# A fused retention and mixture-of-experts layer on 8 cores: group norm's scale in fewer steps, shared expert's up products by halves, other orders and PSUM banks

## The chip, the cores and the metric

The kernel runs on the 8 NeuronCores of one Trainium2 chip. Every core runs the same program on two of the 16 sequences, and no core waits for another. The time is device microseconds of the slowest core; the median of several runs is compared. The program is written instruction by instruction: each engine has its own list, and semaphores order the lists against each other.

## The reference, cut to what matters

```python
x = x + attn(layernorm(x))          # x: 16 sequences of 512 tokens, 128 channels
x = x + ffn(layernorm(x))

def attn(x):                        # retention, 16 heads of 8 channels, decay gamma per head
    q, k, v = x @ wq.T, x @ wk.T, x @ wv.T
    y = ((q k^T) * gamma ** (i - j) for i >= j) @ v
    mean, var = over all tokens and the channels of a head (group norm)
    y = (y - mean) * rsqrt(var + 1e-5) * gn_w + gn_b
    return y @ wo.T

def ffn(x):                         # 8 experts, the top 2 weighed, and one shared expert
    h = silu(x @ w1[e]);  routed = sum_e combine[e] * (h @ w2[e])
    shared = sigmoid(x @ shared_gate_w) * ((silu(x @ gate) * (x @ up)) @ shared_down)
    return routed + shared
```

## The kernel before, in words

**Names.** A core has sequences s = 0 and 1; a sequence has two halves h (or p) of 256 tokens, four tiles t of 128 tokens, and in the scores four groups g of four heads. PSUM is eight banks; `PSUM_PLAN` lists for each bank its uses in order, and `claim` on TensorE waits until the use ahead in that list is `freed`.

**Precision.** Projections and up products are made from rounded values and remainders: a matrix `w` is `w_hi + w_lo`, the input `x_hi + x_lo`, and hi·hi, hi·lo and lo·hi are added in PSUM (L1150 to L1152). ScalarE rounds (`x_high`, `wqkv_high`, `w1_high`, L534), VectorE takes the remainder (`x_low`, `wqkv_low`, L752); the remainder of w1 (1280 columns) is made on GpSimd by halves of 640 (`w1_low`, L458).

**Stages of one sequence.** Layer norm (`stats1`, `mean1`, `var1` on VectorE, the power -1/2 in `rstd1` on GpSimd, `norm1` on VectorE, L791); `transpose_x` (L1160); projections `project_qk_high` (L1171, L1173), `project_qk_low` (L1180), `project_kv`; q and k are scaled by the decay (`q_decay` L799, `keys_decay` L805, `tokens_decay` L821), `mask_q` makes a copy of q for each of four head positions (L575 on ScalarE, L446 on GpSimd, L812 on VectorE), `scores` (L1208), causal mask in `weigh_scores` (from PSUM on VectorE, L827; or copied by ScalarE in `raw_scores` and masked on GpSimd, L466), `state_sums` (L1224), `states`, `carried` (L1251), `values` (L1278). Then the group norm: `own_heads`, `gn_stat`, `gn_moment`, `gn_squares` (L876) on VectorE; `head_means` (L1288) averages over a head on TensorE; `gn_means`, `gn_variance`, `gn_epsilon`, the power in `rstd_gn` on GpSimd, `gn_affine` and `group_norm` (L611) on ScalarE; `output` (L1294), `residual`. The second layer norm follows (`stats2`, `mean2`, `var2` L914, `rstd2` L476, `norm2` L921), `transpose_x2` (L1301), `x2_high`, `x2_low`, `x2_whole`, `up_high` (L1319, L1320), `up_low` (L1326), `logits` (L1308), eight products `up`, the activations `silu` (L645), routing in 14 small steps `route`, and the products `down` (L1342), which VectorE (`combine`, L992) and ScalarE (`weigh`) weigh and GpSimd adds (`total`).

**Order.** Each engine works its list strictly in order, and the lists are written out by hand. The end of the lists around the second layer norm of sequence 0 reads:

```python
# GpSimd                # VectorE                     # TensorE
w1_low(1)               var2(0, 1)                    values(1, 3)
...                     weigh_scores(1, 1, 3)         transpose_x2(0, 0)
w1_low(0)               own_heads(1, 0)               transpose_x2(0, 1)
...                     norm2(0, 0)                   up_high(0)
rstd2(0, 0)             norm2(0, 1)                   logits(0)
rstd2(0, 1)             own_heads(1, 1)               up_low(0)
rstd_gn(1)              x2_low(0, 0)                  head_means(1)
```

TensorE begins with 15 matmuls on zeros (L1350), transposes the first half of x, and does four more of them.

Of the kernel before, what the change touches and what calls it, by code (L numbers as in the profile page):

```python
# [34 lines left out]
    (0, 0, 1), (0, 0, 2), (0, 0, 3), (0, 1, 1), (1, 0, 0), (1, 0, 2), (1, 1, 2),  # L35
)
MASK_ON_ACT = (
    (0, 0, 0), (0, 0, 1), (0, 0, 3), (0, 1, 1), (0, 1, 2), (0, 1, 3), (1, 0, 0), (1, 0, 1), (1, 0, 2), (1, 0, 3),
    (1, 1, 0), (1, 1, 2), (1, 1, 3),
)  # L40
MASK_ON_POOL = (
    (0, 0, 2), (1, 1, 1),
# [15 lines left out]
     ("up", 0, 2), ("out", 1, 0), ("down", 0, 0, 0), ("down", 0, 1, 2), ("up", 1, 3), ("up", 1, 6), ("down", 0, 3, 2),  # L58
     ("down", 1, 2, 0), ("down", 1, 3, 6)],
# [3 lines left out]
     ("down", 1, 0, 2), ("down", 1, 3, 1)],  # L63
    [("kv", 0, 1), ("u", 0, 1), ("x", 1, 1), ("s", 1, 0, 1), ("s", 1, 1, 0), ("y", 1, 0, 0), ("gm", 1), ("up", 0, 6),
     ("x2", 1, 1), ("down", 0, 1, 1), ("down", 0, 3, 0), ("down", 1, 1, 0), ("down", 1, 3, 2)],
    [("s", 0, 0, 0), ("y", 0, 0, 0), ("kv", 1, 1), ("s", 1, 1, 3), ("up", 0, 1), ("out", 1, 1), ("down", 0, 0, 2),
     ("up", 1, 2), ("up", 1, 5), ("down", 0, 3, 1), ("down", 1, 1, 1), ("down", 1, 3, 4)],
    [("s", 0, 0, 1), ("qk", 1, 0), ("y", 0, 1, 0), ("y", 1, 1, 1), ("up", 0, 8), ("up", 1, 0), ("down", 0, 2, 1),
     ("down", 1, 0, 0), ("down", 1, 2, 2)],
# [34 lines left out]
def preln_layer_kernel(nc, x_d, wqkv_d, wo_d, w1_d, w2_d, rw_d, gn_d, decay_d, ident_d, mats_d, sel_d, out_d):  # L104
# [10 lines left out]
    with ctx:  # L115
# [8 lines left out]
        mats = sb("mats", [P, 2 * P + CHUNK + 16 + NT * H])  # L124
        odd_head = mats[:, 2 * P + CHUNK + HQ:2 * P + CHUNK + HQ + 1]
# [20 lines left out]
        xin = sb("xin", [P, SEQ, NT, C])  # L146
        st1 = sb("st1", [P, SEQ, NT, 6])
# [139 lines left out]
        act_whi = sem("act_whi")  # L287
        act_gneg = sem("act_gneg")
# [32 lines left out]
        gn_mean = sem("gn_mean")  # L321
# [11 lines left out]
        dve_out = sem("dve_out")  # L333
        dve_wlo = sem("dve_wlo")
        dve_xlo = sem("dve_xlo")

# [3 lines left out]
        ln1_rstd = sem("ln1_rstd")  # L340
        pool_s = sem("pool_s")
# [33 lines left out]
        def freed(what, s, *at):  # L375
# [13 lines left out]
            if what == "gm":  # L389
                return [(gn_mean, s + 1)]  # L390
# [47 lines left out]
        def _(pool):  # L438
# [15 lines left out]

            def w1_low(n):
# [48 lines left out]
            mask_q(0, 0, 2)  # L504
            rstd1(1, 0)
            weigh_scores(0, 0, 1)
            weigh_scores(0, 0, 2)
            weigh_scores(0, 0, 3)
            w1_low(1)
            weigh_scores(0, 1, 1)  # L510
            w1_low(0)
            mask_q(1, 1, 1)
            rstd_gn(0)
            weigh_scores(1, 0, 0)
            weigh_scores(1, 0, 2)
            weigh_scores(1, 1, 2)
            rstd2(0, 0)
            rstd2(0, 1)
            rstd_gn(1)
# [12 lines left out]
        def _(act):  # L532
# [10 lines left out]

            def store_late():
# [15 lines left out]

            def gn_affine(s):
                act.wait_ge(gn_rstd, s + 1)
                act.wait_ge(act_gneg, 1)
                nc.scalar.activation(gneg[:, s:s + 1], grs[:, s:s + 1], ACT.Copy, scale=gn_neg[:]).then_inc(act_gscale, 1)
                nc.scalar.activation(gab[:, s, 0:1], grs[:, s:s + 1], ACT.Copy, scale=gnp[:, 0:1]).then_inc(act_gab, 1)
                act.wait_ge(act_gscale, s + 1)
                nc.scalar.activation(gab[:, s, 1:2], gm[:, s, 0:1], ACT.Identity, scale=gneg[:, s:s + 1],
# [70 lines left out]
            def silu(s, n):  # L638
# [3 lines left out]
                if n == EXP and s == SEQ - 1:  # L642
                    act.wait_ge(pool_w1lo, 2)
# [27 lines left out]
            mask_q(0, 0, 0)  # L671
            mask_q(0, 0, 1)
            mask_q(0, 0, 3)
            keep_v(0, 0)
            keep_v(0, 1)
            mask_q(0, 1, 1)
            mask_q(0, 1, 2)
            raw_scores(0, 0, 1)
            raw_scores(0, 0, 2)
            x_high(1, 0)  # L680
            first_sum(0)
            mask_q(0, 1, 3)
            raw_scores(0, 0, 3)
            keep_v(1, 0)
            w1_high()
            raw_scores(0, 1, 1)
            mask_q(1, 0, 0)
            x_high(1, 1)
            even_heads(0)
            mask_q(1, 0, 1)  # L690
            mask_q(1, 0, 2)
            mask_q(1, 0, 3)
            mask_q(1, 1, 0)
            mask_q(1, 1, 2)
            keep_v(1, 1)
            raw_scores(1, 0, 0)
            raw_scores(1, 0, 2)
            mask_q(1, 1, 3)
            first_sum(1)
            gn_negative()  # L700
            gn_affine(0)
            group_norm(0, 0)
            raw_scores(1, 1, 2)
            group_norm(0, 1)
            even_heads(1)
# [3 lines left out]
            x2_whole(0, 1)  # L709
            logits(0)  # L710
            silu(0, GATE)
            silu(0, EXP + 0)
            gn_affine(1)
            group_norm(1, 0)
            group_norm(1, 1)
            silu(0, EXP + 1)
# [5 lines left out]
            tanhs(0)  # L722
# [6 lines left out]
            weigh(0, 0)  # L729
            silu(1, GATE)  # L730
            weigh(0, 1)
# [3 lines left out]
            tanhs(1)  # L735
# [3 lines left out]
            weigh(0, 2)  # L739
            silu(1, EXP + 6)  # L740
            silu(1, EXP + 7)
            weigh(0, 3)
# [7 lines left out]
        def _(dve):  # L750
# [6 lines left out]

            def wqkv_low():
                dve.wait_ge(act_whi, 1)
                low(wqkv_lo[:], wqkv[:], wqkv_hi[:], dve_wlo)  # L760

            def x_low(s, h):
                dve.wait_ge(act_xhi, 2 * s + h + 1)
                low(in_pairs(two(xT_lo[:, s], h)), bank("x", s, h)[:, 0:TWO].rearrange("c (n p) -> c n p", n=2),
                    in_pairs(two(xT_hi[:, s], h)), dve_xlo)

# [747 lines left out]
```

## Time and profile before

| what | value |
|---|---|
| time of three runs, us | 75.76 median, 75.50 to 76.48 |
| profiled execution, us | 75.57 |
| its span on the slowest core, us | 73.7 |
| spans of the 8 cores, us | 72.6 to 73.7 |
| granted TensorE clock, mean of each core | 0.992 to 1.000 |
| busy share: TensorE, VectorE, ScalarE, GpSimd | 89%, 75%, 55%, 47% |

The span is counted from the first to the last instruction of a core; 1.9 us of the profiled time lie around it. All times of the trace are counted from the start of the span of core 2. A busy TensorE is not one at its peak, as its matmuls are pipelined.

### The profile page before, as it was taken

To read this page: it belongs to the slowest core of one execution; us is meant where nothing else is said; L and a number is where in the kernel's file an instruction comes from. 1 tells how busy PE (TensorE), PEld (TensorE's weight loads), DVE (VectorE), ACT (ScalarE), POOL (GpSimd) and SP (SyncE) were. 2 spreads that over 40 slices of the span, in tenths; PEclk is the share of its full clock that TensorE was granted. 3 is DMA by queue.
4 is the path that set the end of the run, shared out by engine and by line. 5 is a ranking of instruction groups with operands and counts; after the bars stand their busy time and mean duration, and the time that the engine had idled before them with its cause. 6 is when DMAs were issued, how large, how long until landed. Compare 5 with 4: busy or idle time off the path is not lost.

```text
span 73.6 us, 2221 instructions; the slowest of 8 cores (72.6 to 73.7 us)
## 1 busy us (share of the span) xinstructions
PE 65.4 (89%) x827; PEld 53.6 (73%) x827; DVE 55.4 (75%) x237; ACT 40.7 (55%) x111; POOL 34.6 (47%) x50
## 2 busy tenths in 40 slices
PE   3995799989999769999799999999999999999900
PEld 2433696776778556887488898999988989999800
DVE  1281999998969969799868379894999961884960
ACT  6203269919684299420737999255748389365400
POOL 6433055794997088625003003300386008889950
PEclk9999999999999999999999999999999999999998
DMA  0979179740000000000000000000000200020022
GB/s 3 192 130 276 61 198 269 124 169 0 13 0 0 9 0 0 4 9 0 0 9 0 0 0 0 0 0 4 9 0 0 71 0 0 0 71 0 0 71 76
DMA packets 2730, 3.26 MB, mean 44 GB/s; under 512 B 544, under 2 KB 2464, under 8 KB 2720
## 3 DMA queue, kind: packets, MB, share of 16 engines
q1 hardware_dynamic: 2432, 3.00, 16.0%
q10 hardware_dynamic: 288, 0.13, 0.6%
q8 instruction: 6, 0.10, 0.6%
q14 instruction: 4, 0.03, 0.2%
HBM read 2.60 MB, written 0.52 MB: 42 GB/s over the span
## 4 chain that ended last, share of the span: by engine, by line
PE 72%; DVE 12%; DMA 7%; issue 2%; ACT 2%; SPq 1%
PE bank L1342 22%; DMA wqkv<-in_wqkv 7%; PE bank L1150 7%; PE bank L1151 6%; PE bank L1152 6%; PE bank L1251 5%; PE bank L1278 5%; PE bank L1294 3%; PE bank L1208 3%; PE bank L1224 3%; PE bank L1308 2%; PE bank L1180 2%; PE bank L1319 2%; PE bank L1171 2%; DVE kt L821 1%
## 5 line engine op out<-in xcount | busy, mean ns | idle before, releaser
L1342 PEld LDWEIGHTS bank<-w,hh 128*128 128x128 f32 x144 | 17.4, 192 | 0.6
L1342 PE MATMUL bank<-w,hh 128*128 128x128 f32 x144 | 17.8, 275 | 0.0
L645 ACT ACTIVATE hh<-bank 128x512 f32<-128x512 f32 x16 | 9.2, 602 | 3.8 <-PE bank L1152 3.6
L992 DVE SCALAR_TENSOR_TENSOR res<-bank,cw,res 128x128 f32<-128x128 f32 x24 | 8.2, 341 | 3.6 <-PE bank L1342 3.6
L483 POOL TENSOR_TENSOR accs<-accs 128x256 f32<-128x256 f32 x7 | 5.1, 731 | 10.8 <-DVE accs L992 6.2
L466 POOL TENSOR_TENSOR sm<-sm,mats 128x512 f32<-128x512 f32 x7 | 8.9, 1282 | 1.5 <-ACT sm L534 1.5
L654 ACT ACTIVATE accs<-bank,cw 128x128 f32<-128x128 f32 x21 | 6.2, 369 | 2.3 <-PE bank L1342 2.2
L575 ACT ACTIVATE qbd<-qt,mats 128x256 f32<-128x256 f32 x13 | 6.0, 507 | 1.9 <-DVE qt L799 1.8
L1150 PE MATMUL bank<-x2T_hi,w_hi 128*128 128x512 f32 x16 | 6.9, 433 | 0.0
L1151 PE MATMUL bank<-x2T_lo,w_hi 128*128 128x512 f32 x16 | 6.3, 395 | 0.0
L1152 PE MATMUL bank<-x2T_hi,w_lo 128*128 128x512 f32 x16 | 6.3, 393 | 0.0
L1350 PE MATMUL bank<-idle_in 128*128 128x384 bf16 x19 | 5.1, 440 | 1.1 <-DVE idle_in L999 1.1
L476 POOL TENSOR_TENSOR rs<-ve,mhalf 128x2 f32<-128x2 f32 x4 | 2.8, 700 | 7.1 <-DVE ve L914 7.1
L827 DVE TENSOR_TENSOR sm<-bank,mats 128x512 f32<-128x512 f32 x9 | 6.0, 683 | 0.0
L992 DVE SCALAR_TENSOR_TENSOR accs<-bank,cw,accs 128x128 f32<-128x128 f32 x17 | 5.8, 342 | 0.0
L1224 PE MATMUL bank<-vbd,kt 128*64 128x64 f32 (+1 forms) x64 | 3.9, 238 | 1.0 <-DVE kt L821 1.0
L1224 PEld LDWEIGHTS bank<-vbd,kt 128*64 128x64 f32 (+1 forms) x64 | 2.8, 134 | 2.6 <-ACT vbd L534 1.1
L1350 PEld LDWEIGHTS bank<-idle_in 128*128 128x128 bf16 x19 | 2.3, 128 | 3.2 <-issue 1.9
L1278 PE MATMUL bank<-sm,vbd 64*32 64x128 f32 x256 | 4.6, 273 | 0.1
L471 POOL TENSOR_TENSOR grs<-gve,mhalf 128x1 f32<-128x1 f32 x2 | 1.1, 568 | 7.4 <-DVE gve L890 7.4
L1208 PE MATMUL bank<-qbd,kT 32*64 32x256 f32 x128 | 4.5, 387 | 0.0
L1278 PEld LDWEIGHTS bank<-sm,vbd 64*32 64x32 f32 x256 | 3.6, 105 | 0.7 <-issue 0.5
(119 smaller groups left out, 147.5 us busy)
## 6 DMA issues: line engine op xcount, KB each, us to landing
hh<-in_w SPq DMA_DIRECT2D x1, 640.0 KB, 4.7
w<-in_w SPq DMA_DIRECT2D x1, 576.0 KB, 6.2
out<-res SPq DMA_DIRECT2D x3, 128.0 KB, 1.7
xin<-in_x SPq DMA_DIRECT2D x2, 128.0 KB, 2.7
xin<-in_x SPq DMA_DIRECT2D x1, 256.0 KB, 5.7
state_decay<-in_decay SPq DMA_DIRECT2D x1, 224.0 KB, 5.9
mats<-in_mats SPq DMA_DIRECT2D x1, 200.0 KB, 5.5
wqkv<-in_wqkv SPq DMA_DIRECT2D x1, 192.0 KB, 5.0
```

Source lines behind the costliest of these rows:

```text
L466: nc.gpsimd.tensor_tensor(weighed(s, p, g), weighed(s, p, g), rep(causal, 2 * HQ), ALU.mult).then_inc(pool_s, 1)
L645: nc.scalar.activation(out, bank("up", s, n)[:, :], ACT.Silu).then_inc(act_silu, 1)
L654: nc.scalar.activation(accs[:, t % 2, n, :], tile(bank("down", s, t, g), n), ACT.Copy, scale=cw[:, s, t, e:e + 1]).then_inc(act_moe, 1)
L992: nc.vector.scalar_tensor_tensor(acc, y, w, acc, ALU.mult, ALU.add).then_inc(dve_moe, 1)
L1150: nc.tensor.matmul(out, w_hi, x_hi, start=True, stop=False)
L1151: nc.tensor.matmul(out, w_hi, x_lo, start=False, stop=False)
L1152: return nc.tensor.matmul(out, w_lo, x_hi, start=False, stop=True)
L1208: last = nc.tensor.matmul(by_head(out), kT[rows, s, own], qbd[rows, s, :, own], start=True, stop=True)
L1224: ins = nc.tensor.matmul(out.rearrange("p (q j d) -> p q j d", q=2, j=PAIRS), kt[keys, s, n, rows], diag_of(s, n, r, half), start=start, s ...
L1278: last = nc.tensor.matmul(by_head(bank("y", s, p, c)[rows, (t % 2) * PAIRED:(t % 2) * PAIRED + PAIRED]), vbd[keys, s, t, j, rows], weighed ...
L1342: mm = nc.tensor.matmul(tile(bank("down", s, t, g), n), tile(hh[:, s, e, :], t), tile(w2, e), start=True, stop=True)
L1350: nc.tensor.matmul(banks[WARM_BANK][:, 0:3 * P], idle_in[:, 0:P], idle_in[:], start=True, stop=True)
```

## The change

1. **Group norm.** `gn_means` (the copy of the means from PSUM to SBUF) is gone; `gn_variance` reads both means from the bank and makes minus the variance, `gn_epsilon` multiplies by -1 and takes the maximum with epsilon, and `head_means` begins with an extra product of constants (`no_eps`) that adds epsilon to the mean square, before it waits for `gn_squares`. `gneg` is now `gn_neg` times the mean (`gn_shift`) and is made on ScalarE before the power is there; `gn_affine` has two instructions left.
2. **First projection.** `project_qk_high` does the two products with `wqkv_hi` first and waits for `wqkv_lo` only then. `transpose_x(0, 1)` stands ahead of the four warming matmuls.
3. **Sequence 1's first layer norm** moves from VectorE to ScalarE, as x·rs + nb, where nb = -mean·rs is made by one small instruction on VectorE (`minus1`) and one on GpSimd (`bias1`).
4. **w1's remainder.** `w1_low(1)` (columns 640 to 1279, the shared expert's among them) stays on GpSimd, behind `rstd2(0, 1)`; `w1_low(0)` goes to VectorE, between `norm2(0, 0)` and `norm2(0, 1)`. `w1_high` moves behind `group_norm(0, 1)`.
5. **Shared expert's up products** with `x2T_hi` are made for each half of x2 alone: `up_high(s, h)`, four matmuls of 256 columns in place of two of 512 at each half.
6. Masks and masked scores are shared out anew among the engines (GpSimd masks five q copies in place of two), all four lists and the bank plan are redrawn.

```diff
-                pe.wait_ge(dve_xn, 2 * s + h + 1)
+                pe.wait_ge(*((dve_xn, h + 1) if s == 0 else (act_xn, h + 1)))
...
+                for w in (wqkv_hi, wqkv_lo):
+                    if s == 0 and h == 0 and w is wqkv_lo:
+                        pe.wait_ge(dve_wlo, 1)
+                    for n in range(2):
+                        nc.tensor.matmul(two(bank("qk", s, h), n), w[:, n * C:n * C + C], two(xT_hi[:, s], h), ...
...
             def head_means(s):
-                pe.wait_ge(gn_square, s + 1)
...
+                nc.tensor.matmul(bank("gm", s)[:, 0:2], avg8[:], no_eps, start=True, stop=False)
+                pe.wait_ge(gn_square, s + 1)
+                nc.tensor.matmul(bank("gm", s)[:, 0:2], avg8[:], gmv[:, s], start=False, stop=True).then_inc(pe_gm, 1)
...
+            def up_high(s, h):
+                pe.wait_ge(act_x2hi, 2 * s + h + 1)
+                if s == 0 and h == 0:
+                    pe.wait_ge(pool_w1lo, 1)
+                    pe.wait_ge(dve_w1lo, 1)
...
+            def gn_shift(s):
+                act.wait_ge(act_gneg, 1)
+                act.wait_ge(gn_diff, s + 1)
+                nc.scalar.activation(gneg[:, s:s + 1], bank("gm", s)[:, 0:1], ACT.Copy, scale=gn_neg[:]).then_inc(act_gscale, 1)
...
+            def norm1(h):                       # ScalarE, sequence 1
+                act.wait_ge(ln1_bias, 1)
+                for t in (2 * h, 2 * h + 1):
+                    last = nc.scalar.activation(xn[:, SEQ - 1, t, :], xin[:, SEQ - 1, t, :], ACT.Identity,
+                                                scale=rs1[:, SEQ - 1, t:t + 1], bias=nb1[:, t:t + 1])
```

The same lists as above read after the change:

```python
# GpSimd                # VectorE                     # TensorE
weigh_scores(1, 1, 3)   var2(0, 1)                    values(1, 2)
rstd2(0, 0)             norm2(0, 0)                   transpose_x2(0, 0)
rstd2(0, 1)             w1_low(0)                     values(1, 3)
w1_low(1)               norm2(0, 1)                   transpose_x2(0, 1)
rstd_gn(1)              own_heads(1, 0)               up_high(0, 0)
                        x2_low(0, 0)                  up_high(0, 1)
                        x2_low(0, 1)                  up_low(0)
                        own_heads(1, 1)               logits(0)
```

At the places that the prediction speaks of, the new lists are: TensorE `transpose_x(0, 0)`, `transpose_x(0, 1)`, `keep_warm(4)`, `project_qk_high(0, 0)`, `project_kv(0, 0)`, `project_qk_low(0, 0)`; later `scores(1, 0)`, `project_kv(1, 0)`, `project_kv(1, 1)`, `head_means(0)`, `state_sums(1, 0)`. VectorE `gn_moment(0)`, `tokens_decay(1, 0)`, `gn_squares(0)`, `weigh_scores(1, 0, 0)`, `gn_variance(0)`, `tokens_decay(1, 1)`, `gn_epsilon(0)`; earlier `states(0, 0)`, `weigh_scores(0, 0, 0)`, `mask_q(0, 1, 3)`, `weigh_scores(0, 0, 2)`, `x_low(1, 0)`. GpSimd `weigh_scores(1, 0, 1)` ahead of `rstd_gn(0)`. In the last stage the eight `up` of sequence 1 stand among the `down` of sequence 0 in three runs in place of five.

## Rows read from the trace of the kernel before

**Rows 1.** The page, part 1: busy time, share, instructions.
```profile
PE 65.4 (89%) x827; PEld 53.6 (73%) x827; DVE 55.4 (75%) x237; ACT 40.7 (55%) x111; POOL 34.6 (47%) x50
```

**Rows 2.** Chain that ended last: start us, us, what.
```profile
8.28 0.38 PE bank L1171
...
26.43 0.34 DVE kt L821
...
61.50 8.72 PE bank L1342 x78
```

**Rows 3.** Waits of TensorE: us in total, times, longest us.
```profile
PE bank L1224 <- DVE kt L821: 1.1, 1, 1.1
PE bank L1171 <- DVE wqkv_lo L752: 0.9, 1, 0.9
PE bank L1319 <- ACT x2T_hi L534: 0.5, 1, 0.5
PE bank L1150 <- DVE xT_lo L752: 0.3, 1, 0.3
```

**Rows 4.** Timeline of TensorE: start us, us, line, operation, count.
```profile
8.86 0.38 PE L1160 MATMUL bank<-ident,xn 128*128 128x128 f32 x2
...
36.48 0.47 PE L1319 MATMUL bank<-x2T_hi,w_hi 128*128 128x512 f32 x1 [0.52 <-ACT x2T_hi L534]
...
37.50 0.95 PE L1308 MATMUL bank<-rw,x2T 128*128 128x9 f32 x8
...
38.86 0.28 PE L1288 MATMUL bank<-gmv,avg 128*128 128x2 f32 x2
39.00 0.47 PE L1150 MATMUL bank<-x2T_hi,w_hi 128*128 128x512 f32 x1
39.31 0.39 PE L1151 MATMUL bank<-x2T_lo,w_hi 128*128 128x512 f32 x1
39.54 0.40 PE L1152 MATMUL bank<-x2T_hi,w_lo 128*128 128x512 f32 x1
```

**Rows 5.** Timeline of VectorE, first half of the span.
```profile
7.67 0.56 DVE L752 TENSOR_TENSOR wqkv_lo<-wqkv,wqkv_hi 128x384 fp32r<-128x384 f32 x1 [2.01 <-ACT wqkv_hi L534]
...
13.91 1.36 DVE L812 TENSOR_SCALAR qbd<-qt,mats 128x256 f32<-128x256 f32 x1
...
25.84 0.15 DVE L881 COPY gm<-bank 128x2 f32<-128x2 f32 x1
26.02 0.22 DVE L885 SCALAR_TENSOR_TENSOR gvar<-gm 128x1 f32<-128x1 f32 x1
...
33.29 0.17 DVE L914 TENSOR_SCALAR ve<-mv 128x2 f32<-128x2 f32 x1
...
34.36 1.11 DVE L921 TENSOR_SCALAR x2n<-res,mv,rs 128x128 f32<-128x128 f32 x4
```

**Rows 6.** Tile m on VectorE: duration ns min/median/max, first and last start us.
```profile
L951 DVE TENSOR_TENSOR m<-mats,ix x2: 191/322/453, 40.8 to 54.1; 128x32 f32<-128x32 f32 x2
```

**Rows 7.** Timeline of GpSimd.
```profile
13.84 1.27 POOL L466 TENSOR_TENSOR sm<-sm,mats 128x512 f32<-128x512 f32 x1 [1.00 <-ACT sm L534]
...
15.08 1.32 POOL L466 TENSOR_TENSOR sm<-sm,mats 128x512 f32<-128x512 f32 x1
...
21.49 1.57 POOL L458 TENSOR_TENSOR w_lo<-hh,w_hi 128x640 fp32r<-128x640 f32 x1
...
33.12 1.37 POOL L476 TENSOR_TENSOR rs<-ve,mhalf 128x2 f32<-128x2 f32 x2 [1.80 <-DVE ve L914]
...
53.96 0.50 POOL L485 TENSOR_TENSOR accs<-accs 128x128 f32<-128x128 f32 x1
```

**Rows 8.** Timeline of ScalarE.
```profile
7.54 0.38 ACT L534 ACTIVATE xT_hi<-bank 128x256 fp32r<-128x256 f32 x1
...
28.11 0.29 ACT L564 ACTIVATE gneg<-grs,gn_neg 128x1 f32<-128x1 f32 x1
28.90 0.60 ACT L611 ACTIVATE yn<-yh,gab 128x256 f32<-128x256 f32 x1
```

More of the change, by code:

```diff
@@ L1041, in _ @@
             gn_moment(0)
+            tokens_decay(1, 0)
             gn_squares(0)
-            weigh_scores(1, 0, 1)
-            gn_means(0)
+            weigh_scores(1, 0, 0)
             gn_variance(0)
+            tokens_decay(1, 1)
             gn_epsilon(0)
-            tokens_decay(1, 1)
             weigh_scores(1, 0, 3)
@@ L1050, in _ @@
             weigh_scores(1, 1, 0)
+            states(1, 1)
+            residual(0, 0)
+            stats2(0, 0)
             weigh_scores(1, 1, 1)
-            residual(0, 0)
-            states(1, 1)
-            stats2(0, 0)
+            mean2(0, 0)
             residual(0, 1)
-            mean2(0, 0)
+            var2(0, 0)
             stats2(0, 1)
-            var2(0, 0)
             mean2(0, 1)
             var2(0, 1)
-            weigh_scores(1, 1, 3)
+            norm2(0, 0)
+            w1_low(0)
+            norm2(0, 1)
             own_heads(1, 0)
-            norm2(0, 0)
-            norm2(0, 1)
-            own_heads(1, 1)
             x2_low(0, 0)
             x2_low(0, 1)
+            own_heads(1, 1)
             gn_stat(1, 0)
@@ L1071, in _ @@
             gn_squares(1)
-            route(0, 0)
-            gn_means(1)
+            shared_up(0)
             gn_variance(1)
             gn_epsilon(1)
+            route(0, 0)
             route(0, 1)
@@ L1163, in project_qk_high @@
             def project_qk_high(s, h):
-                if s == 0:
-                    pe.wait_ge(dve_wlo, 1)
+                if s == 0 and h == 0:
+                    pe.wait_ge(act_whi, 1)
                 pe.wait_ge(act_xhi, 2 * s + h + 1)
                 claim("qk", s, h)
-                for n in range(2):
-                    out, cols = two(bank("qk", s, h), n), slice(n * C, n * C + C)
-                    nc.tensor.matmul(out, wqkv_hi[:, cols], two(xT_hi[:, s], h), start=n == 0, stop=False,
-                                     skip_group_check=True)
-                    nc.tensor.matmul(out, wqkv_lo[:, cols], two(xT_hi[:, s], h), start=False, stop=False,
-                                     skip_group_check=True)
+                for w in (wqkv_hi, wqkv_lo):
+                    if s == 0 and h == 0 and w is wqkv_lo:
+                        pe.wait_ge(dve_wlo, 1)
+                    for n in range(2):
+                        nc.tensor.matmul(two(bank("qk", s, h), n), w[:, n * C:n * C + C], two(xT_hi[:, s], h),
+                                         start=n == 0 and w is wqkv_hi, stop=False, skip_group_check=True)
             def project_qk_low(s, h):
@@ L1310, in logits @@
                 last.then_inc(pe_lg, 1)
[L1312 to L1320 removed]
+            def up_high(s, h):
+                pe.wait_ge(act_x2hi, 2 * s + h + 1)
+                if s == 0 and h == 0:
+                    pe.wait_ge(pool_w1lo, 1)
+                    pe.wait_ge(dve_w1lo, 1)
+                for n in (GATE, UP):
+                    if h == 0:
+                        claim("up", s, n)
+                    for w in (w1_hi, w1_lo):
+                        nc.tensor.matmul(two(bank("up", s, n), h), tile(w, 8 + n), two(x2T_hi, h),
+                                         start=h == 0 and w is w1_hi, stop=False, skip_group_check=True)
             def up_low(s):
@@ L1354, in _ @@
             transpose_x(0, 0)
+            keep_warm(0)
+            transpose_x(0, 1)
             keep_warm(4)
             project_qk_high(0, 0)
-            keep_warm(0)
-            transpose_x(0, 1)
+            project_kv(0, 0)
             project_qk_low(0, 0)
-            project_kv(0, 0)
             project_qk_high(0, 1)
@@ L1363, in _ @@
             project_qk_low(0, 1)
+            state_sums(0, 0)
             scores(0, 0)
-            state_sums(0, 0)
+            state_sums(0, 1)
             transpose_x(1, 0)
-            state_sums(0, 1)
+            carried(0, 0)
             project_qk_high(1, 0)
-            project_kv(1, 0)
+            scores(0, 1)
+            transpose_x(1, 1)
             project_qk_low(1, 0)
-            scores(0, 1)
-            carried(0, 0)
-            transpose_x(1, 1)
             values(0, 0)
@@ L1381, in _ @@
             scores(1, 0)
+            project_kv(1, 0)
             project_kv(1, 1)
@@ L1414, in _ @@
             down(0, 0, 2)
+            up_high(1, 0)
             transpose_x2(1, 1)
             down(0, 1, 0)
-            up_high(1)
+            up_high(1, 1)
+            down(0, 1, 1)
             logits(1)
-            down(0, 1, 1)
             up_low(1)
```

242 lines of the change are left out of this document (129 added, 113 removed), and 8 rows, old and new, of the table PSUM_PLAN.

## The prediction, written before the changed kernel was run

> **What bounds the kernel now.** I read the page's first part, then the chain that ended last, then TensorE's waits, and last the engines' timelines around each wait. TensorE is busy 89% of the span [rows 1]. The chain says the same by place: the last 78 `down` products run without a gap up to 70.2 us [rows 2], and from 36.48 on TensorE waits for nothing. Ahead of that it waits four times for work [rows 3]: 0.9 us for `wqkv_lo`, 0.3 for `xT_lo`, 1.1 for `kt` (`tokens_decay(1, 1)`, which VectorE reaches only after the group norm's small steps; it is on the chain [rows 2]) and 0.5 for `x2T_hi`. That is 2.8 us in all, of which 0.4 to 0.6 of the first can't go, as its input comes off a DMA. So whatever the change does to other engines, it can give about 2.3 us, and only if the gain ahead of 36.48 reaches the up products: behind them only TensorE's own list counts.
>
> **Start.** The first product begins at 8.28 because the remainder of wqkv is ready at 8.23 [rows 2, 5]. Now it asks only for `xT_hi`, written by 7.54 + 0.38 = 7.92 [rows 8], so it begins at 7.96: 0.32 us. The two products with `wqkv_lo` still find their remainder at 8.23. `transpose_x(0, 1)` now runs while the weights are on their way; on TensorE's path it cost the better part of its 0.38 us [rows 4], I take 0.3. Bounds: 0.3 and 0.7 for the two. `project_kv(0, 0)` needs `x_low(0, 0)`, which now follows `wqkv_low` directly (8.15 + 0.42 by the pace of such steps), so no wait is put in place.
>
> **First half of the attention.** `transpose_x(1, 0)`, `project_qk_high(1, 0)` and `scores(0, 1)` now come before `project_qk_low(1, 0)`, and `project_kv(1, 0)` far later, so the 0.3 us for `xT_lo` goes [rows 3]. Layer norm's four steps of about 0.28 us leave VectorE, ScalarE gets them; ScalarE is busy 55% [rows 1], and its list reaches them about 0.4 us before TensorE asks, so they cost nothing; without that cover the price would be up to 0.8 us.
>
> **Group norm.** The copy `gn_means` took 25.84 to 26.02 with its wait: 0.18 us less [rows 5]. On ScalarE three instructions lay between 28.11 and 28.90 [rows 8]; one of three moves ahead of the power: 0.25 less. The extra product costs TensorE 0.14 us each time (38.86 to 39.00 for one of these) [rows 4]. The 1.1 us for `kt` [rows 3] goes, since `tokens_decay(1, 1)` and `state_sums` no longer stand behind the norm's last steps. A wait takes its place: `tokens_decay(1, 0)` now waits for ScalarE's copy of v out of `project_kv(1, 0)`, which TensorE makes only after `scores(1, 0)`, and `gn_squares(0)` is queued behind it. By my walk TensorE reaches its second product about 0.35 us before the squares are there. On GpSimd the power stands behind `weigh_scores(1, 0, 1)`, 1.27 us [rows 7], which costs the norm 0.6 us; it is hidden, as `output(0, 0)` on TensorE also stands behind `state_sums(1, 1)`. Sum up to `output(0, 0)`: 0.32 + 0.3 + 0.3 + 1.1 - 0.35 - 0.14 = 1.5 us. Bounds 0.8 and 2.1: the lower has the new wait 0.7 longer, the upper has none of it and the full transposes.
>
> **Second layer norm and w1's remainder.** This is where I expect most of the gain to be given back. `var2(0, 1)` ended at 33.46 [rows 5] and ends 1.5 earlier, 31.95. Behind it stand three things that use SBUF on two engines at once: GpSimd's power for the second half (1.37/2 = 0.7 us [rows 7]) and `w1_low(1)` (1.57 [rows 7]); VectorE's `norm2(0, 0)` and `norm2(0, 1)` (1.11/2 = 0.55 each [rows 5]) and `w1_low(0)`. For this last the trace has no row; from 32 columns in 0.19 [rows 6] and 384 in 0.56 [rows 5] it is 0.56 + 256 x 1.05 ns = 0.83 us. Do these go beside each other? Three rows say no. `mask_q` on VectorE, a step of SBUF to SBUF, took 1.36 us, from 13.91 to 15.27; GpSimd's masking had begun at 13.84 and ended at 15.11, so VectorE stood until then and ran in 0.16 [rows 5, 7]. `route` step 4 with two SBUF inputs took 0.19 us once and 0.45 once, at 54.05, with GpSimd at work from 53.96 to 54.46 [rows 6, 7]. And GpSimd's next masking took 1.32 in place of 1.27 [rows 7]: VectorE was let in between two instructions of GpSimd.
>
> So the steps queue. The first half's norm and GpSimd's power meet: both done at about 33.0. Then VectorE, let in first, does `w1_low(0)` to 33.8 and `norm2(0, 1)` to 34.3, and GpSimd its `w1_low(1)` from 34.3 to 35.9. `up_high(0, 0)` needs that (its columns are the shared expert's), so it begins at 35.9, not at the 34.65 where TensorE would otherwise be, and both halves end at 36.9. Before, `up_high` ended at 37.50 [rows 4]. Gain 0.6 of the 1.5. If instead GpSimd gets in between `w1_low(0)` and `norm2(0, 1)`, the norm ends near 35.9, `transpose_x2(0, 1)` and `x2_high(0, 1)` follow, and the halves end at 37.3: gain 0.2. I take the first, by the masking row, in which VectorE was the one let in.
>
> Whether `norm2` itself has to queue no row shows, as it never met GpSimd. The Trainium skill (VectorE: DVE Perf Modes, What auto-detection actually checks) says that an operation whose single source and destination lie in SBUF takes the mode that uses both ports; by it `norm2` queues like the mask, and the second order above stays possible. If it did not queue, only the first order would be.
>
> **Last stage.** Nothing waits from 36.48 on, and products by halves of 256 columns cost what two of 512 do, but for changes of kind: the first product behind one starts the next after 0.31 in place of 0.23 us (39.00, 39.31, 39.54 [rows 4]), 0.08 each. More of them: `head_means(1)` between two `up`, `output` split, `up_high(1)` split, and its own product: about 5 x 0.08 + 0.14; fewer: five runs of `up` become three, -0.16; and small ones of mixed kind. Sum +0.26 us, bounds 0.1 and 0.5. Banks: walking through the new plan with the durations of the old steps, the tightest place I find is `down(1, 0, 2)`, the shared expert among it, which needs the last silu, about 0.15 us ahead. It would cost 0.3 if late; TensorE's cover at that place was 0.5.
>
> **Sum.** 75.57 - 0.6 + 0.26 = 75.23 for an execution like the profiled one, whose span is 73.7 and whose time is 0.19 below the median of three; beside that median the forecast is **75.4 us**.
>
> **Rivals.** (a) *The port does not hold them up*: the two remainders and the norms run side by side, or the power ends earlier than I think. Then TensorE reaches the half products at 34.65 and ends them at 35.7, 1.8 us before the 37.50: 75.57 - 1.8 + 0.26 = 74.0, 74.2 beside the median. For it: that nothing of 640 columns was seen to queue on VectorE. Against it: the three rows. (b) *Slower: `mask_q(0, 1, 3)` loses to GpSimd.* VectorE reaches it at about 13.9, and GpSimd's `weigh_scores(0, 0, 1)` starts about 14.1, when ScalarE's copy lands. If that order turns, the mask stands 1.27 us as at 13.91 before; behind it are `weigh_scores(0, 0, 2)` and `x_low(1, 0)`, whose banks `scores(0, 1)` claims: TensorE loses 0.8 us and so does all that follows. 75.4 + 0.8 = 76.2. It decides from 0.2 us of lag on. (c) *The layer norm's queue in the worse order*, gain 0.2: 75.8; it belongs to the forecast. (d) Something in the last stage, a late bank or a longer wait at the group norm, or a TensorE that is granted less than its present 1.00 after an idle stretch of over a microsecond: 77 or more. That `wqkv_hi` first does nothing (the products wait for `xT_hi` beyond 8.23) is possible too and costs 0.3.
>
> **How the numbers follow.** Forecast with (c), 74.6 to 75.9: 0.47. (a), 73.5 to 74.6: 0.28. (b), 75.9 to 76.8: 0.17. (d): 0.08. The range 74.0 to 76.4 leaves out about a tenth on each side. A measurement of this kernel can tell about 2% from no change. Faster by over 2% is under 74.25, most of (a): 0.23; slower by over 2% is over 77.27, nearly all of (d): 0.07; the rest 0.70.
>
> **What will show it.** Right: the first L1171 product's successor starts near 7.96; no wait for `kt` of 1.1; a wait of about 0.3 us at the second product of `head_means(0)`; `w1_low(0)`, `norm2` or GpSimd's `w1_low(1)` with a duration well over 0.83, 0.28 or 1.57 (a queued step carries its wait in its duration), and over 1 us of TensorE idle ahead of the half products; `mask_q(0, 1, 3)` under 0.5. Wrong: `up_high(0, 1)` ended by 36.0 speaks for (a); a mask of over 1 us for (b); a gain at `output(0, 0)` outside 0.8 to 2.1 us, or a stall behind `logits(0)`, for none of them.

## The result: 0.7% slower, and the profile after

The changed kernel takes 76.39 us (median of 22 runs, 75.47 to 76.86), the kernel before 75.73 in the same comparison. The ratio is 1.0072, with a 95% interval of 1.0052 to 1.0093. Some executions of either kernel run in a slower state, which the ratios here leave out, so that a ratio can differ from the quotient of two medians. The forecast was 75.4 us and faster; the sign is wrong. The profiled execution after took 76.18 us.

The first view is the spans. Before, they ran from 72.6 to 73.7 us. After:

```profile
core 0: 74.4 us, clock 0.991
core 1: 73.6 us, clock 0.992
core 2: 74.3 us, clock 1.000
core 3: 72.1 us, clock 1.000
core 4: 72.7 us, clock 1.000
core 5: 73.4 us, clock 1.000
core 6: 72.7 us, clock 0.990
core 7: 74.3 us, clock 1.000
```

Some cores are faster than any was, some slower, with hardly a difference in clock. Part of that is the landing of the first loads. So I counted each core's times from its first product on. The last `down` product ended 61.9 us behind it before (core 6: 61.4); after, 61.6 on cores 3 to 6, but 62.6 to 63.2 on cores 0, 1, 2 and 7. TensorE's busy share and the unbroken run of `down` at the end are much as before [rows 1, 2], now in the page and the chain:

```profile
PE 67.0 (90%) x839; PEld 54.8 (74%) x839; DVE 54.8 (74%) x233; ACT 40.9 (55%) x112; POOL 36.3 (49%) x53
```
```profile
62.90 8.05 PE bank L1378 x72
```

The waits of TensorE on the slowest core say where the time went (us in total, times, longest):

```profile
PE bank L1335 <- DVE x2n L956: 0.7, 1, 0.7
PE bank L1241 <- issue: 0.6, 1, 0.6
PE bank L1320 <- DVE kt L858: 0.4, 1, 0.4
PE bank L1206 <- ACT xT_hi L548: 0.2, 1, 0.2
```

Of [rows 3], the 1.1 us for `kt` at `state_sums`, the 0.3 for `xT_lo` and the 0.5 for `x2T_hi` are gone. New are a wait for `x2n` (`transpose_x2`), one for `kt` at `head_means`, and one that waits for nothing: "issue", inside `scores` (L1241). TensorE's timeline of core 0 (start us, us, line, operation, count, idle ahead) shows `scores(1, 0)` in two pieces:

```profile
21.90 1.08 PE L1241 MATMUL bank<-qbd,kT 32*64 32x256 f32 x22
23.59 0.67 PE L1241 MATMUL bank<-qbd,kT 32*64 32x256 f32 x10 [0.61 <-issue]
```

and core 3 in one, as every core had it before:

```profile
20.87 1.12 PE L1241 MATMUL bank<-qbd,kT 32*64 32x256 f32 x32
```

On cores 0, 1, 2 and 7 this stage took 2.36, 2.09, 2.63 and 2.35 us in place of 1.12, and in each the pause followed the 22nd record. What else differs is an instruction block, that is, a piece of an engine's program on its way into the engine. The page's part on DMA queues has, after,

```profile
q8 instruction: 7, 0.11, 0.7%
```

that is 7 blocks of 16 KB. By stretches of 1 us (the last figure is GB/s; 16 is one block) core 0 has one at 21 to 22,

```profile
20.00:21.00 1.00, 1.00 (x28) 0.70 (x30) 0.51 (x4) 0.00 (x0) 0.90 (x1) 1.00 0.00 0
21.00:22.00 1.00, 1.00 (x72) 0.80 (x64) 1.00 (x4) 0.29 (x1) 0.23 (x1) 1.00 0.08 16
```

and core 3, without a pause, already at 18 to 19:

```profile
18.00:19.00 1.00, 1.00 (x16) 0.86 (x16) 1.00 (x3) 0.39 (x3) 1.00 (x3) 1.00 0.06 16
```

The block comes at 20.0 to 21.5 us on the four paused cores and at 18.5 to 19.5 on the others. By stretches of 0.05 us, TensorE went on 2.3 to 2.8 us behind its landing on the paused cores; on the others 3.1 us or more lay between the landing and the same record. That TensorE's instructions came late was the theory to be tested; that masks, banks or accesses to SBUF and PSUM at this place paused it was the rival.

The second thing to see is VectorE and GpSimd at the second layer norm (core 0, start us, us):

```profile
33.43 0.60 DVE L956 TENSOR_SCALAR x2n<-res,mv,rs 128x128 f32<-128x128 f32 x2
33.95 0.82 DVE L788 TENSOR_TENSOR w_lo<-hh,w_hi 128x640 fp32r<-128x640 f32 x1
34.68 1.83 DVE L956 TENSOR_SCALAR x2n<-res,mv,rs 128x128 f32<-128x128 f32 x2
```
```profile
33.60 0.73 POOL L487 TENSOR_TENSOR rs<-ve,mhalf 128x2 f32<-128x2 f32 x1 [0.21 <-DVE ve L949]
34.30 1.87 POOL L469 TENSOR_TENSOR w_lo<-hh,w_hi 128x640 fp32r<-128x640 f32 x1
```

`norm2(0, 1)` took 1.83 us for what `norm2(0, 0)` did in 0.60, and ended 0.3 us behind GpSimd's `w1_low(1)`: it was held. That is the queue of the prediction, in the worse of its two orders.

### The profile page after: what moved, and what is told of

Read it like the earlier page. It is cut to its first block, busy times and chain, and to the rows that moved or that the text cites. A ratio compares the mean times of both kernels' runs of the same rounds, so it can differ in the third digit from the quotient of the medians.

```text
span 74.4 us, 2246 instructions; the slowest of 8 cores (72.1 to 74.4 us)
## 1 busy us (share of the span) xinstructions
PE 67.0 (90%) x839; PEld 54.8 (74%) x839; DVE 54.8 (74%) x233; ACT 40.9 (55%) x112; POOL 36.3 (49%) x53
## 4 chain that ended last, share of the span: by engine, by line
PE 73%; DVE 11%; DMA 7%; issue 2%; ACT 2%; SPq 1%; ACTq 0%
PE bank L1378 22%; DMA wqkv<-in_wqkv 7%; PE bank L1183 7%; PE bank L1241 7%; PE bank L1185 6%; PE bank L1184 6%; PE bank L1257 5%; PE bank L1206 3%; DVE x2n L956 3%; PE bank L1311 3%; PE bank L1355 3%; PE bank L1284 2%; PE bank L1342 2%; PE bank L1213 2%; PE bank L1362 1%
## 5 line engine op out<-in xcount | busy, mean ns | idle before, releaser
L451 POOL TENSOR_SCALAR qbd<-qt,mats 128x256 f32<-128x256 f32 x5 | 4.6, 926 | 5.3 <-DVE qt L836 5.3
L600 ACT ACTIVATE qbd<-qt,mats 128x256 f32<-128x256 f32 x10 | 4.5, 499 | 2.8 <-DVE qt L836 2.6
L1241 PE MATMUL bank<-qbd,kT 32*64 32x256 f32 x128 | 5.1, 388 | 0.6 <-issue 0.6
L548 ACT ACTIVATE sm<-bank 128x512 f32<-128x512 f32 x7 | 4.1, 595 | 0.9 <-PE bank L1241 0.9
L956 DVE TENSOR_SCALAR x2n<-res,mv,rs 128x128 f32<-128x128 f32 x8 | 3.6, 496 | 0.9 <-POOL rs L487 0.8
```

The costliest lines, as they stand in the source:

```text
L1241: last = nc.tensor.matmul(by_head(out), kT[rows, s, own], qbd[rows, s, :, own], start=True, stop=True)
```

## Experiments

Ratios are to the kernel before, from the same chip, with 95% intervals; "behind the first product" is as above.

**1. w2's load late in the changed kernel** (its own semaphore, waited for ahead of the first `down`).

```diff
-            for dst, src in (..., (rw, rw_d), (w2, w2_d)):
+            for dst, src in (..., (rw, rw_d)):
                 load(dst[:], src, ffn_loaded)
+            sp.wait_ge(pe_gm, 1)
+            load(w2[:], w2_d, w2_loaded)
```

> The changed kernel, but the load of w2 (the last of the early loads) is issued only after head_means(0), at about 26 us, in place of about 12; its first use is near 46 us. In the changed kernel four cores (0, 1, 2, 7) stood for 0.3 to 0.9 us in the middle of scores(1, 0) with nothing awaited, and the stage took 2.1 to 2.6 us there, 1.12 on the other four. Theory F (TensorE's instructions come late, because the instruction queue's 16 KB blocks share the DMA engines with the loads of w1 and w2): with less traffic between 12 and 17 us the block comes in time, scores(1, 0) takes 1.1 to 1.2 us on all eight cores, all cores end within 0.6 us of each other but for core 6, the slowest core gains 1.0 us or more, 75.0 to 75.4 us, ratio to the kernel before 0.990 to 0.996. Rival S (the stall comes from the work itself: masks, banks or reads and writes of SBUF and PSUM that meet in this place): nothing changes, scores(1, 0) over 2 us on some cores, 76.3 us, ratio 1.007.

Measured: 74.88 us, before 75.25, ratio 0.9949 (0.9921 to 0.9977). On all eight cores `scores(1, 0)` took 1.12 us and the block landed at 18.0 to 19.0. Core 0:

```profile
21.31 1.12 PE L1244 MATMUL bank<-qbd,kT 32*64 32x256 f32 x32
```

The spans are 72.2 to 72.9 us, the last product ended 61.5 to 61.6 behind the first on every core. Nothing of masks, banks or engines was touched, so the rival falls. How the early load makes the block late is not shown: in the changed kernel the loads had ended by 16.5 us at the latest on the paused cores (by 14.0 on core 1), 4.5 to 6.5 us ahead of the block. This kernel is also what the prediction described, without the pause: 0.5% faster, where the forecast said 0.5%.

**2. The kernel before with the same late load.**

> The kernel before, with the same delay of w2's load (issued after head_means(0), at about 26 us). It had no pause in scores(1, 0). Theory F: no block of instructions is late there, so nothing changes but noise, ratio 0.998 to 1.002. If w2's early load costs more than late instructions (a slower landing of w1, x or the tables that VectorE or TensorE wait for), this kernel gains too, by as much as the changed one: ratio 0.99 or less.

Measured: ratio 1.0009 (0.9984 to 1.0035). The late load is worth nothing where no block is late; TensorE reached `scores(1, 0)` some 1.5 us later there.

**3. Eleven small matmuls added to the warming**, 22 instructions more.

```diff
             keep_warm(WARM_UP)
+            for _ in range(11):
+                nc.tensor.matmul(banks[WARM_BANK][:, 0:8], idle_in[:, 0:P], idle_in[:, 0:8], start=True, stop=True)
```

> The changed kernel with 11 matmuls of 8 columns on zeros added at the end of the first warming ones, that is 22 more instructions of TensorE ahead of everything. They lie in TensorE's wait for x and cost at most 0.2 us. Theory F (late instruction block): the boundary between blocks moves 11 matmuls earlier in the work, so the pause on the cores that have one comes after about 11 matmuls of scores(1, 0) in place of 22 and is as long or longer, as TensorE reaches it 0.3 us earlier. Rival S (the pause comes from the work at that place): it stays after 22 matmuls of scores(1, 0).

Measured: 74.97 us in a single execution, and no pause on any core. More executions followed:

> The changed kernel with 11 matmuls of 8 columns added in the warming, timed this time. Its one look showed no pause in scores(1, 0) on any of the eight cores, and the instruction blocks that landed at 20 to 21 us on the four paused cores of the changed kernel landed at 17.5 to 18.5. Theory F (the pause is a late block of instructions, whose place and time depend only on how many instructions stand ahead): the 22 added instructions make the kernel faster by about what the pause cost, 74.9 to 75.3 us, ratio 0.990 to 0.996. Rival L (that one look was luck, and the pause comes and goes from run to run): the median is that of the changed kernel less nothing, ratio 1.003 or more, with a wide scatter.

Measured: 75.83 us, ratio 1.0011 (0.9975 to 1.0046), between the two numbers. In this profile cores 0 and 7 have a pause, but in the first `values`:

```profile
17.70 0.85 PE L1311 MATMUL bank<-sm,vbd 64*32 64x128 f32 x36
19.15 0.66 PE L1311 MATMUL bank<-sm,vbd 64*32 64x128 f32 x28 [0.60 <-issue]
```

I had expected it 11 matmuls further ahead in `scores(1, 0)`. From record 36 here to record 22 of `scores(1, 0)` the list has 28 + 4 + 16 + 2 + 64 + 22 = 136 records. A record is a weight load and a matmul. The Trainium skill (Runtime: NRT & Kernel Launch, Instruction fetch mechanics) has instructions fetched ahead in blocks of 16 KiB, which are 256 instructions; the blocks of 16 KB in the DMA rows agree. By that figure a block is an estimated 128 records, or a few fewer with what else stands in the list, and 128 + 11 = 139. So the place fits a boundary one block ahead, moved by the added instructions. The run of experiment 4, whose list has no added matmuls, has such a pause on core 3, in the same first `values`:

```profile
17.12 0.92 PE L1311 MATMUL bank<-sm,vbd 64*32 64x128 f32 x47
18.30 0.48 PE L1311 MATMUL bank<-sm,vbd 64*32 64x128 f32 x17 [0.25 <-issue]
```

It stands behind record 47, so the 11 added matmuls moved this boundary by 11 records, to 36, and from record 47 to record 22 of `scores(1, 0)` it is 125 records, one block. That the pauses lie whole blocks apart (experiment 8 has a third place), with nothing changed but 22 instructions of warming, speaks against any cause in the work of `scores(1, 0)`. The block at 20.55 us (core 0) was not the one waited for, as TensorE had gone on at 19.15; one had landed at 16.85, 2.3 us ahead of that, as in the changed kernel. Why one boundary is late in one execution and another in the next is not shown. The expectation of the place was wrong, and so was the full gain: w2's load still ran, and two cores still paused.

**4. w1's parts early** in the changed kernel: `w1_high` behind `even_heads(0)`, GpSimd's `w1_low(1)` behind `mask_q(1, 1, 0)`, VectorE's `w1_low(0)` behind `gn_moment(0)`.

> The changed kernel with w1's rounding and remainder made early: w1_high behind even_heads(0) on ScalarE, w1_low(1) on GpSimd behind mask_q(1, 1, 0), w1_low(0) on VectorE behind gn_moment(0); all three lie in idle time of their engines (1.3 us of 2.3, 1.6 of 3.6, 0.8 of 2.4). Theory P (two engines at SBUF take turns, so norm2(0, 1) stood 1.2 us behind GpSimd's w1_low(1)): norm2(0, 1) takes 0.6 in place of 1.83 us, TensorE's wait of 0.7 to 0.9 us for x2n and most of the 0.4 around it go, the half products end 1.0 to 1.4 us earlier against output(0, 0), and the time falls by 0.9 to 1.3 us: 75.1 to 75.5, ratio 0.991 to 0.997. Rival N (norm2(0, 1) only looked long, or TensorE then waits for the power on GpSimd or for values(1, 3)): the wait moves and under 0.4 us is gained, ratio 1.002 to 1.007. The pause in scores(1, 0) stays in either case.

Measured: 78.88 us, ratio 1.0464 (1.0416 to 1.0511). Both theories missed this. `norm2(0, 1)` did take 0.60 us, as the first had it. But look at core 4, VectorE and then GpSimd:

```profile
22.05 0.26 DVE L908 BATCH_NORM_AGGREGATE gmv<-gst 128x2 f32<-128x24 f32 x1
...
22.23 1.63 DVE L788 TENSOR_TENSOR w_lo<-hh,w_hi 128x640 fp32r<-128x640 f32 x1
23.78 0.41 DVE L858 TENSOR_TENSOR kt<-bank,mats 128x256 f32<-128x256 f32 x1
24.11 1.16 DVE L913 SCALAR_TENSOR_TENSOR gmv<-gmv 128x1 f32<-128x1 f32 x1
```
```profile
21.62 1.56 POOL L469 TENSOR_TENSOR w_lo<-hh,w_hi 128x640 fp32r<-128x640 f32 x1
23.99 1.26 POOL L477 TENSOR_TENSOR sm<-sm,mats 128x512 f32<-128x512 f32 x1 [0.82 <-ACT sm L548]
```

VectorE's `w1_low(0)` stood behind GpSimd's and took 1.63 in place of 0.82 us, to 23.86. That made `tokens_decay(1, 0)` and `gn_squares(0)` late: counted from the first product of `project_kv(1, 0)`, they began at 1.87 and 2.20 us, in experiment 1 at 1.55 and 1.89 on the same core. GpSimd's next mask began at 2.08 in both. So it now came before `gn_squares(0)`, and a step on one column took 1.16 us in place of 0.21, and TensorE:

```profile
24.34 0.35 PE L1320 MATMUL bank<-mats,avg 128*128 128x2 f32 x2 [0.74 <-DVE kt L858]
25.33 0.38 PE L1322 MATMUL bank<-gmv,avg 128*128 128x2 f32 x2 [0.64 <-DVE gmv L913]
25.64 0.98 PE L1257 MATMUL bank<-vbd,kt 128*64 128x64 f32 x16
26.55 2.01 PE L1241 MATMUL bank<-qbd,kT 32*64 32x256 f32 x32
```

This happened on cores 1, 2, 4, 5 and 6, with idle stretches of 0.74 to 0.76 and 0.62 to 0.64 us. On 1, 4 and 5 the granted clock then fell to 0.50, the lower of its two levels (1.2 of 2.4 GHz), on core 4 from 27 to 36 us, and what ran at it took nearly twice as long. On 2 and 6 it stayed at 1.00 behind the same stretches, and no run shows what decides. Cores 4 and 6 at 27 to 28 us (the third figure from the right is the clock):

```profile
27.00:28.00 1.00, 1.00 (x32) 0.54 (x16) 0.84 (x4) 0.81 (x3) 1.00 (x2) 0.50 0.03 8
27.00:28.00 1.00, 1.00 (x32) 0.65 (x32) 0.97 (x3) 0.55 (x3) 0.94 (x2) 1.00 0.00 0
```

The last product ended 66.0 us behind the first on core 4 and 64.5 on cores 1 and 5, 61.6 to 61.9 on the five that kept the clock. The ratio rests on one of six executions, but all six took 77.7 to 79.2 us. Cores 0, 3 and 7 bear the order of events out: their instructions were late (`scores(1, 0)` took 1.6 to 1.9 us), so `w1_low(0)` was over in time, and `gn_squares(0)` took 0.21.

**5. w1's parts where no step meets a long one of GpSimd**, on top of experiment 1: as in 4, but VectorE's `w1_low(0)` between `x2_low(0, 0)` and `x2_low(0, 1)`, and the wait for it at `up(0, EXP + 0)`.

```diff
             x2_low(0, 0)
+            w1_low(0)
             x2_low(0, 1)
...
             def up(s, n):
+                if (s, n) == (0, EXP):
+                    pe.wait_ge(dve_w1lo, 1)
```

> The changed kernel with w2's load late (no pause), and w1's parts moved with no step of VectorE beside a long one of GpSimd: w1_high behind even_heads(0), w1_low(1) on GpSimd behind mask_q(1, 1, 0), w1_low(0) on VectorE between x2_low(0, 0) and x2_low(0, 1), where GpSimd is idle; only up(0, EXP+0) waits for it. Theory P (turns at SBUF): norm2(0, 1) takes 0.6 us in place of 1.8, w1_low(0) 0.82, gn_squares(0) 0.21 in place of the 1.16 of the last try, no clock loss; the half products end 0.9 to 1.2 us earlier against output(0, 0): 73.8 to 74.2 us where the kernel with w2 late alone gave 74.9, ratio 0.981 to 0.986. Rival K (what made the last try slow was w1_high or GpSimd's w1_low(1) being early at all, as its 1.55 us lie beside tokens_decay and gn_squares): gn_squares is held again, the clock falls, over 77 us.

Measured: 74.75 us, before 75.56, ratio 0.9872 (0.9833 to 0.9910); again with the last runs:

> The fastest so far once more, beside the two above on one chip, with five rounds: 0.987 as measured, interval 0.983 to 0.991 before; if the 1% between its runs on one chip and another is the chip's, it moves as the two others do.

0.9834 (0.9790 to 0.9878). The waits of core 3 have none for `x2n` left:

```profile
PE bank L1323 <- DVE kt L861: 0.4, 1, 0.4
PE bank L1196 <- DVE xn L831: 0.3, 1, 0.3
```

The last product ends at 60.7 to 60.8 on most cores, 0.8 us ahead of experiment 1. So the order of these steps at SBUF cost the change 0.8 us. `gn_squares(0)` ran at 24.54 in 0.21 us, with GpSimd's mask at 24.74: a margin of 0.2 us, as in the changed kernel.

**6. `project_kv(1, 0)` ahead of `scores(1, 0)`**, on top of 1.

> The changed kernel with w2's load late, and project_kv(1, 0) ahead of scores(1, 0) on TensorE. The wait of 0.43 us at head_means(0) for tokens_decay(1, 0) comes from project_kv(1, 0), ScalarE's keep_v(1, 0) and tokens_decay(1, 0) in a row. If that chain is the wait, it goes (keep_v(1, 0) starts about 1.0 us earlier, head_means(0) at once), 0.4 us faster than with w2 late alone at the output, and at the half products only what is not lost in the wait for norm2(0, 1), so 0.1 to 0.4 us at the end: 74.5 to 74.8, ratio 0.989 to 0.994. If the scores, now 0.7 us later, are what is late next (raw_scores on ScalarE, masks on GpSimd ahead of rstd_gn(0)), nothing is gained, ratio 0.995 or more.

Measured: ratio 0.9913 (0.9886 to 0.9939). The wait for `kt` is gone, but `scores(1, 1)` takes 1.54 us in place of 1.15, and the last product ends at 61.53 on seven cores, as in 1. The second expectation holds: the wait stood beside another. The difference of the two ratios is not seen in the traces.

**7. The group norm's old steps**, on top of 1.

```diff
-                nc.tensor.matmul(bank("gm", s)[:, 0:2], avg8[:], no_eps, start=True, stop=False)
...
+            def gn_means(s):
+                nc.vector.tensor_copy(gm[:, s], bank("gm", s)[:, 0:2]).then_inc(gn_mean, 1)
```

> The changed kernel with w2's load late, and only the group norm's steps as they were before the change: gn_means copies the means, gn_affine has three instructions, head_means has no extra product. By the rows the copy costs 0.18 us and the third instruction 0.25, but the power on GpSimd stands behind weigh_scores(1, 0, 1) and output(0, 0) behind state_sums(1, 1), with 0.2 us of room, while the two extra products of head_means cost 0.2 us each on TensorE. Theory H (the shorter scale lies beside other work): same or 0.1 to 0.3 us faster than with w2 late alone, ratio 0.991 to 0.996. Rival G (the group norm's chain is on the path): 0.2 to 0.4 us slower, ratio 0.998 to 1.001.

Measured: ratio 1.0003 (0.9979 to 1.0027), `output(0, 0)` 0.4 and the end 0.5 us later than in 1. My expectation missed; the rival holds. Core 3's VectorE shows how:

```profile
25.59 0.16 DVE L916 COPY gm<-bank 128x2 f32<-128x2 f32 x1
25.78 0.54 DVE L920 SCALAR_TENSOR_TENSOR gvar<-gm 128x1 f32<-128x1 f32 x1
26.25 0.41 DVE L856 TENSOR_TENSOR kt<-bank,mats 128x256 f32<-128x256 f32 x1
```

The old `gn_variance` reads SBUF and was held (0.54 us) by GpSimd's mask; the new one reads PSUM and takes 0.29 beside it. Behind it `tokens_decay(1, 1)` is 0.35 us later against `kt` of the first half, and `scores(1, 1)`, which claims its bank, took 1.58 us.

**8. The up products whole again**, on top of 5.

> The fastest so far (w2 late, w1's parts moved), but the shared expert's up products with x2T_hi by 512 columns again, four matmuls in place of eight for each sequence. With halves, the first four run while ScalarE still copies the second half (34.22 to 34.94 on core 3, next at 34.94); whole, the four of 512 columns start at 34.9 and take 0.92 in place of the 0.65 that was left: 0.25 us later in sequence 0; in sequence 1, where nothing waits, four changes of kind fewer, 0.1 us back. So 0.1 to 0.3 us slower than that kernel, ratio 0.988 to 0.991. Rival (the halves cost more than they cover, 0.1 us each time): same or 0.1 faster, ratio 0.985 to 0.987.

Measured: 75.31 us, ratio 0.9945 (0.9906 to 0.9983), more than was expected. `logits(0)` starts 0.3 us later, as worked out; the other 0.35 comes later, of which 0.17 is a wait at `transpose_x2(1, 1)` that `up_high(1, 0)` had filled; the rest stays open. That is counted on core 4. Core 0 ended its last product 62.3 us behind the first, 1.0 behind core 4, as it paused for its instructions in `values(1, 3)`:

```profile
33.33 0.64 PE L1314 MATMUL bank<-sm,vbd 64*32 64x128 f32 x24
34.42 0.42 PE L1314 MATMUL bank<-sm,vbd 64*32 64x128 f32 x8 [0.45 <-issue]
```

This place is 248 records, or two blocks of 124, behind record 22 of `scores(1, 0)`. A block had landed at 31.6, right behind w2's load, which now ran from 26.5 to 30.8. So what this ratio lies above that of experiment 5 is not the price of the whole products alone.

**9. Without the extra product of constants**, on top of 5: `gn_epsilon` adds epsilon in place of the maximum with it, so the clamp of the variance is left out.

> The fastest so far, but without the extra product of constants in head_means: epsilon is added in gn_epsilon in place of the maximum with epsilon (the clamp of the variance at epsilon is left out). The product takes 0.21 us of TensorE each time, both stand on its path: 0.2 us for sequence 0, which comes out at state_sums(1, 0), and 0.2 for sequence 1 behind the first up: 0.4 us faster, 74.3 in place of 74.7, ratio 0.980 to 0.984. Rival (what follows waits for VectorE or ScalarE anyway, as output(0, 0) for yn): only the second, 0.2 us, ratio 0.984 to 0.986.

Measured: 74.33 us, ratio 0.9827 (0.9767 to 0.9888); again:

> The version without the extra products once more, beside the last, with five rounds: its median of four was 74.33 with a wide interval. By the trace all its cores end the last product 0.3 to 0.35 us earlier than with the extra products: ratio 0.980 to 0.985.

74.12 us, before 75.58, ratio 0.9818 (0.9779 to 0.9856). The last product ends at 60.3 to 60.4, 0.35 us ahead of 5: the two products cost that much. It is the fastest version, 1.8% ahead of the kernel before, though its interval meets that of 5.

**10. The first projection's order alone, in the kernel before.**

> The kernel before, with only the first projection's order of the change: project_qk_high does both products with wqkv_hi first, transpose_x(0, 1) stands ahead of the four warming matmuls, project_kv(0, 0) ahead of project_qk_low(0, 0). The prediction took 0.32 us for the earlier first product and 0.3 for the transposes off the path, 0.6 in all. Theory: what is gained at scores(0, 0), 0.3 to 0.6 us, is given back there or at the next wait, as VectorE's keys_decay and tokens_decay and ScalarE's masks set that stage (the 0.3 us wait for xT_lo and the 1.1 for kt stand behind it): 0 to 0.3 us at the end, ratio 0.996 to 1.000. Rival: TensorE's path is the path, 0.5 us or more at the end, ratio under 0.994.

Measured: 78.56 us, ratio 1.0392 (1.0335 to 1.0449). It failed as a test of the term, since I had left VectorE's list as it was: `norm1(0, 1)` stands behind `wqkv_low` there, so the transposes, moved ahead, waited for the load of wqkv, and the first products ran at the lower clock. Core 4:

```profile
8.64 0.69 PE L1160 MATMUL bank<-ident,xn 128*128 128x128 f32 x2 [2.58 <-DVE xn L791]
9.12 1.49 PE L1350 MATMUL bank<-idle_in 128*128 128x384 bf16 x4
```

**11. The same with VectorE's order of the change.**

> The last try of the first projection's order alone was slow because transpose_x(0, 1) waits for norm1(0, 1), which stands behind wqkv_low in VectorE's old list: TensorE stood 1.4 to 2.7 us and the granted clock fell to 0.50. Here VectorE has the new list's order too: norm1(0, 1) ahead of wqkv_low, x_low(0, 1) directly behind x_low(0, 0). If that explains it, TensorE waits under 0.5 us ahead of the first product, the clock stays at 1.00, the first product starts about 0.2 us earlier against the landing of wqkv, the transposes' 0.26 us leave the stage, and scores(0, 0) follows 0.2 to 0.3 us earlier behind the first product. At the end the gain is what is not lost in the waits for xT_lo and kt behind it: 0.2 to 0.5 us, ratio 0.993 to 0.997. Rival: the wait is for wqkv in either order (a DMA), and nothing is gained, 0.999 or more.

Measured: ratio 1.0025 (0.9992 to 1.0058): nothing gained. The first product began 0.97 to 1.47 us behind the start of `wqkv_high`, before the change 1.17, since the transposes now ahead of it waited for `norm1(0, 1)`. A new wait stands at `scores(0, 0)`:

```profile
PE bank L1208 <- ACT qbd L575: 0.7, 1, 0.7
```

ScalarE's masks of q are late there, so what TensorE gains ahead of them would be lost.

## Why the prediction was wrong

**The bound** was right: TensorE's own list, and behind the up products nothing waits. **The step that failed** is the first rival's and the forecast's common ground: that an engine which waits for no data runs. The text looked for a late instruction nowhere; its case (d) named a late bank or a clock. TensorE now reaches `scores(1, 0)` 1.7 us earlier (13.84 in place of 15.37 behind the first product, and 0.2 at the start), and there, on half the cores, its own instructions were late: it paused for 0.3 to 0.9 us, and the stage took 1.0 to 1.5 us more. The sum has no term for this, and the time is that of the slowest core. Experiment 1 takes exactly this away, and gives a ratio of 0.9949: 75.37 us beside the median of 75.76, where the forecast was 75.4. That agreement rests on terms that missed in both directions:

- *Start, 0.6 us* (0.32 + 0.3): too high. From the start of `wqkv_high` to the first product it was 1.17 us and is 0.96, so 0.2 us; alone it gives nothing at the end (experiment 11), as the masks come next. The changed kernel has no such wait; that this is because its list has `state_sums(0, 0)` ahead of `scores(0, 0)`, and shares the masks out otherwise, is argued, not shown.
- *`xT_lo` 0.3 and `kt` 1.1 gone*: right. *New wait 0.35 at the second product of `head_means(0)`*: 0.4, but at the extra first one, whose claim of its bank waits for `tokens_decay(1, 0)`; `gn_squares` is there in time. *The extra product, 0.14*: 0.35 us for the two (experiment 9).
- *Sum to `output(0, 0)`, 1.5 us*: 1.3 on the cores without a pause (20.4 in place of 21.5 behind the first product, and 0.2).
- *Group norm's scale, hidden*: its steps were left out of the sum. Taking them back costs 0.5 us (experiment 7), not by their length but because one of them stood behind GpSimd.
- *Second layer norm*: the queue came, in order (c), for which 0.2 of the gain was to be left; about 0.75 was (28.66 in place of 29.22 us to the end of the up products by halves, and 0.2). GpSimd's power did not hold `norm2(0, 0)` or `w1_low(0)`: they ran in 0.60 and 0.82 us beside it. So GpSimd began `w1_low(1)` earlier than I had it.
- *Last stage, +0.26*: 32.94 in place of 32.71 us from there to the end, +0.23. That is luck in part: the items that the prediction lists come to 0.4 + 0.14 - 0.16 = 0.38, and what takes them to 0.26 is not said.
- *Rival (a), the port does not hold*: fell; experiment 5 shows what it would have given. *Rival (b), the mask loses to GpSimd*: fell in this execution, with GpSimd's masking of scores starting at 14.31, 0.43 us behind it:

```profile
13.88 0.34 DVE L849 TENSOR_SCALAR qbd<-qt,mats 128x256 f32<-128x256 f32 x1
```

That the 76.2 us of rival (b) is the number nearest to the measured 76.39 is luck. The mechanism of (b) was real at another place: in experiment 4 it hit `gn_squares(0)` on five cores, with the clock of (d) behind it on three.

## What to carry to other kernels

Where TensorE pauses for nothing in the middle of a run of equal matmuls, look at the instruction queue's blocks in the DMA rows: a large load that is not needed yet can be what makes them late. Holding it back cost nothing here (experiment 2), but it can meet a later block (experiment 8). A finely tuned list must be checked for its margins against GpSimd: a step on one column that reads SBUF can be held for the whole of a GpSimd step, and where TensorE waits for it, the clock can go as well. Undo or copy one part of a change only with every list that it leans on.

## What the runs showed of the hardware

- TensorE was paused by its own instructions: 0.3 to 0.9 us of "issue", 1.0 to 1.5 us in all, where a 16 KB block landed at 20 to 21.5 us rather than 18 to 19.5. The places of the pauses in three runs lie 125 and 248 records apart, and TensorE went on 2.3 to 2.8 us behind the landing of a block. The Trainium skill (Runtime: NRT & Kernel Launch, Instruction fetch mechanics) calls the crossing of such a boundary mostly hidden; on four of the eight cores here it was not, and the measurement decides.
- Not every step of VectorE on SBUF was held beside GpSimd. Held were `w1_low` (1.63 in place of 0.82), `norm2` (1.83 for 0.60), `gn_squares` (1.16 for 0.21) and the old `gn_variance` (0.54). Not held were the aggregation of the moments (0.26 us at 22.05 beside GpSimd's `w1_low(1)`), and, beside GpSimd's power on two columns, `norm2(0, 0)` (0.60) and `w1_low(0)` (0.82).
- Behind idle stretches of 0.74 and 0.64 us, one soon after the other, TensorE was granted 0.50 for some 6.5 to 10 us on three cores and stayed at 1.00 on two; a single one of 0.93 (the wait for `x2n` in experiment 1) left it at 1.00.
